# A fused FFN, gated delta attention and FFN: semaphores for GpSimd's drains, later statistics and bias, and k transposed by DMA

### What is the reference?

```python
# x: (8, 8192, 1024) float32; ln = layer norm without weights
ffn(h)  = h @ W.T + b + h @ (up_aux @ (lora_up @ (lora_down @ down_aux))).T
x = x + 0.5 * ffn(ln(x))
x = x + attn(ln(x))
x = x + 0.5 * ffn(ln(x))

# attn: 16 query heads, 4 key/value heads (each used by 4 query heads), D = 64
q, k, v = conv4(h @ Wq.T), conv4(h @ Wk.T), conv4(h @ Wv.T)   # causal, 4 taps, per channel
q, k    = l2norm(q), l2norm(k)
beta    = sigmoid(h @ Wbeta.T + b_beta)
gk      = -exp(A_log) * softplus(h @ Wgk.T + dt_bias)
for each token t:                                     # per head
    S = S * exp(gk[t])
    S = S + beta[t] * outer(k[t], v[t] - k[t] @ S)
    o[t] = q[t] @ S / sqrt(D)
y = (rmsnorm(o) * rms_w * silu(h @ Wgate.T)) @ Wproj.T
```

### What does the change do?

The two transposes of k on TensorE (with an identity, into PSUM) and ScalarE's copy of them into kt are gone; one DMA transpose from kvc into kt takes their place, behind the q1 taps of the SyncE queue. GpSimd's drains become semaphores that it raises and waits for itself. The statistics of tile m move on VectorE from ahead of the gate to the end of the period, GpSimd's rstd 1 from the end of a period to the next period behind DbS, its add_bias 1 behind the gk steps, ScalarE's normalize 1 behind raw kv, and the transpose of hT 1 behind the kv taps. In the prologue the order of the first loads, statistics and weight loads changes.

```diff
@@ pe_program
-            def k_transposes(n):
-                for blk in range(2):
-                    i = e.matmul(out=SBb[:, 768 + blk * 128:768 + (blk + 1) * 128],
-                                 lhsT=kvc[n % 2][:, blk * 128:(blk + 1) * 128],
-                                 rhs=ident[:, :], start=True, stop=True, is_transpose=True)
-                i.then_inc(s_kvtr, 1)
...
                     conv_q("cq0", a, 0)
-                    e.wait_ge(s_kvc, upto(a))
-                    e.wait_ge(s_U, 2 * upto(s))
-                    k_transposes(a)
...
                     e.wait_ge(s_U, 2 * s + 2)
-                    e.wait_ge(s_kt, upto(a))
                     s_second(s, 1)
@@ dve_program, prologue: stats of tile 0 moved behind the lt copies,
@@ the wait for ldc and the scaling of bgrow and rms moved behind wf
...
@@ dve_program, period
                 if live(q):
                     s_level(q, 5)
+                if live(a):
+                    gate_in("g0", a, 0)
...
+                if live(q):
+                    attn_of(q, 0)
+                    attn_of(q, 1)
+                if live(w):
+                    e.wait_ge(s_xb["3"], upto(w))
+                    residual("f20", w, 0)
+                if live(a):
+                    gate_in("g1", a, 1)
                 if live(m) and m > 0:
                     e.wait_ge(ldx[m % XB], 16 * (m // XB + 1))
                     for nh in range(2):
...
-                if live(a):
-                    gate_in("g0", a, 0)
...
-                if live(q):
-                    attn_of(q, 0)
-                    attn_of(q, 1)
-                if live(w):
-                    e.wait_ge(s_xb["3"], upto(w))
-                    residual("f20", w, 0)
-                if live(a):
-                    gate_in("g1", a, 1)
@@ act_program, period
-                if live(n1):
-                    normalize("1", n1)
                 if live(a):
                     if a >= 2:
                         e.wait_ge(s_halo, upto(a - 2))
                     raw_of("kv", a)
+                if live(n1):
+                    normalize("1", n1)
                 if live(q):
                     ee_of(q, 0)
...
-                    e.wait_ge(s_kvtr, upto(a))
-                    e.wait_ge(s_KV, upto(q))
-                    e.activation(out=kt[:, :], in_=SBb[:, 768:1024], func=Act.Copy).then_inc(s_kt, 1)
@@ gp_program, rstd
-                e.tensor_scalar(out=rs[k][:, 0:1], in0=mv[k][:, 1:2], scalar1=1e-5, scalar2=None, op0=Alu.add)
-                e.drain()
-                e.tensor_tensor(out=rs[k][:, 1:2], in0=rs[k][:, 0:1], in1=cst[:, 1:2], op=Alu.pow)
-                e.drain()
+                e.tensor_scalar(out=rs[k][:, 0:1], in0=mv[k][:, 1:2], scalar1=1e-5, scalar2=None,
+                                op0=Alu.add).then_inc(s_var[k], 1)
+                e.wait_ge(s_var[k], 2 * n + 1)
+                e.tensor_tensor(out=rs[k][:, 1:2], in0=rs[k][:, 0:1], in1=cst[:, 1:2],
+                                op=Alu.pow).then_inc(s_var[k], 1)
+                e.wait_ge(s_var[k], 2 * n + 2)
@@ gp_program, period: the drain ahead of DbS and the three of the gk steps
@@ become semaphores in the same way
...
                     e.tensor_tensor(out=DbS[:, :, :], in0=bm[:, :, :], in1=Dm[:, :, :], op=Alu.mult).then_inc(s_DbS, 1)
+                if live(n1) and n1 > 0:
+                    rstd("1", n1)
+                if live(q):
                     e.tensor_tensor(out=ik[:, :], in0=ssq[:, :],
...
                     gate_of(q, 1)
-                if live(n1):
-                    if n1 == 0:
-                        e.wait_ge(s_bias, 1)
-                    add_bias("1", n1)
                 if live(a):
                     e.wait_ge(s_zs, upto(a))
...
                     e.tensor_tensor(out=Rl[:, :, :], in0=over_heads(maskI[:, :]), in1=hh(gkl[:, :]),
                                     op=Alu.mult).then_inc(s_R, 1)
+                if live(n1):
+                    if n1 == 0:
+                        e.wait_ge(s_bias, 1)
+                    add_bias("1", n1)
...
-                if live(m):
+                if m == 0:
                     rstd("1", m)
                 if p == -2:
...
-                    e.wait_ge(ldwf[7], 16)
+                    e.wait_ge(s_hT["1"], 16)
                     weights("wqT", wq, ldq, C, 0, 512)
-                    weights("wqT", wq, ldq, C, 512, 512)
+                    weights("wqT", wq, ldq1, C, 512, 512)
@@ sp_program, period: hT 1 behind the kv taps, and
                     taps("q1", a)
+                    e.wait_ge(s_kvc, a + 1)
+                    e.wait_ge(s_KV, a)
+                    e.dma_start_transpose(out=kt[:, :, :], in_=kvc[a % 2][:, 0:256]).then_inc(s_kt, 16)
```

More of the change, by code:

```diff
@@ L173, in build_program @@
         kvc = [sb(f"kvc{i}", [128, 512], BF16) for i in range(2)]
-        kt = sb("kt", [128, 256], BF16)
+        kt = sb("kt", [128, 2, 128], BF16)
         qc = [sb(f"qc{i}", [128, 8, 128], BF16) for i in range(2)]
@@ L234, in build_program @@
         s_set = sem("s_set")
+        s_var = {k: sem("s_var" + k) for k in "123"}
+        s_bm, s_gkf, s_gkh, s_row = [sem(n) for n in ("s_bm", "s_gkf", "s_gkh", "s_row")]
         s_bias = sem("s_bias")
         ldb = sem("ldb")
+        ldq1 = sem("ldq1")
         ldwf = [sem(f"ldwf{i}") for i in range(8)]
@@ L282, in build_program @@
         stage2 = wg[:, :].bitcast(F32)
-        NLDC = 5
-        NLDM = 8
+        NLDC = 3
+        NLDM = 10
         FIRST = {"kv": 8, "q0": 0, "q1": 4}
@@ L569, in pe_program @@
                     if a == 0:
-                        e.wait_ge(ldq, 32)
+                        e.wait_ge(ldq1, 16)
                     feature_major("q1", a, wq, C, 4)
@@ L634, in dve_program @@
         def dve_program(e):
[L635 to L638, removed]
             e.memset(Sdec[:, :, :], 0.0)
@@ L642, in dve_program @@
             e.drain().then_inc(s_set, 1)
-            e.wait_ge(ldx[0], 16)
-            for nh in range(2):
-                e.bn_stats(out=st["1"][:, nh * 6:(nh + 1) * 6], in_=xr[0][:, nh * 512:(nh + 1) * 512])
-            e.drain()
-            e.bn_aggr(out=mv["1"][:, :], in_=st["1"][:, :]).then_inc(s_mv["1"], 1)
             for nh in range(2):
@@ L656, in dve_program @@
                 e.drain().then_inc(s_lt, 1)
+            e.wait_ge(ldx[0], 16)
+            for nh in range(2):
+                e.bn_stats(out=st["1"][:, nh * 6:(nh + 1) * 6], in_=xr[0][:, nh * 512:(nh + 1) * 512])
+            e.drain()
+            e.bn_aggr(out=mv["1"][:, :], in_=st["1"][:, :]).then_inc(s_mv["1"], 1)
             for cb in range(8):
@@ L665, in dve_program @@
                                            op0=Alu.mult, op1=Alu.add).then_inc(s_wf, 1)
+            e.wait_ge(ldc, 16 * NLDC)
+            e.wait_ge(s_negA, 1)
+            e.tensor_scalar_mul(out=bgrow[:, 8:12], in0=bgrow[:, 8:12], scalar1=-1.0)
+            e.tensor_scalar_mul(out=rms[:, :], in0=rms[:, :], scalar1=RMS_SCALE)
             e.wait_ge(ldb, 16)
@@ L788, in dve_program @@
                     s_level(q, 5)
[L789 to L798, removed]
                 if live(a):
@@ L813, in dve_program @@
                     gate_in("g1", a, 1)
+                if live(m) and m > 0:
+                    e.wait_ge(ldx[m % XB], 16 * (m // XB + 1))
+                    for nh in range(2):
+                        e.bn_stats(out=st["1"][:, nh * 6:(nh + 1) * 6], in_=xr[m % XB][:, nh * 512:(nh + 1) * 512])
+                    stats("1", m)
+                if p == -1:
+                    e.wait_ge(ldm, 16 * NLDM)
+                    e.tensor_tensor(out=dg[:, :, :], in0=id2[:, :].unsqueeze(1).broadcast_to((128, 48, 64)),
+                                    in1=cw[:, :].unsqueeze(2).broadcast_to((128, 48, 64)), op=Alu.mult)
+                    e.drain().then_inc(s_init, 1)
         def act_program(e):
@@ L981, in gp_program @@
                     e.wait_ge(s_b, upto(q))
-                    e.tensor_tensor(out=bm[:, :, :], in0=over_heads(maskN[:, :]), in1=hh(bb[q % 2][:, :]), op=Alu.mult)
-                    e.drain()
+                    e.tensor_tensor(out=bm[:, :, :], in0=over_heads(maskN[:, :]), in1=hh(bb[q % 2][:, :]),
+                                    op=Alu.mult).then_inc(s_bm, 1)
+                    e.wait_ge(s_bm, q + 1)
                     e.tensor_tensor(out=DbS[:, :, :], in0=bm[:, :, :], in1=Dm[:, :, :], op=Alu.mult).then_inc(s_DbS, 1)
+                if live(n1) and n1 > 0:
+                    rstd("1", n1)
+                if live(q):
                     e.tensor_tensor(out=ik[:, :], in0=ssq[:, :],
@@ L997, in gp_program @@
                     e.wait_ge(s_pb, upto(a - 1))
[L998 to L1001, removed]
+                    e.tensor_tensor(out=gkf[:, :], in0=zs[:, 0:4], in1=bgrow[:, 8:12],
+                                    op=Alu.mult).then_inc(s_gkf, 1)
+                    e.wait_ge(s_gkf, a + 1)
```

(21 more changed lines are left out.)

### Where does the old version spend its time?

One profiled execution on the slowest core, in us unless ns is written; L12 is line 12 of the kernel. 1 busy time (PEld: TensorE's weight loads), 2 busy tenths in 40 slices (PEclk: granted clock), 3 DMA queues, 4 the chain that ended last, 5 costly groups with the idle time before them and its releaser, 6 DMA issues.

```text
span 2077.3 us, 84360 instructions; the slowest of 8 cores (2065.5 to 2077.3 us)
## 1 busy us (share of the span) xinstructions
PE 1909.1 (92%) x30868; PEld 1314.5 (63%) x30868; DVE 1361.0 (66%) x2843; ACT 1140.5 (55%) x2178; POOL 1477.0 (71%) x2125
## 2 busy tenths in 40 slices
PE   3469999999999999999999999999999999999985
PEld 0356666666666666666666666666666666666652
DVE  4136767676776767677676767766676767677653
ACT  0235555656555555555556555655655565655541
POOL 2256777777777777777777777777777777777752
PEclk9779999999999999999999999999999999999997
DMA  9542343344334334333433433333333334434311
GB/s 204 92 89 54 94 100 84 79 99 99 78 91 99 89 74 99 99 78 90 99 92 77 98 95 84 84 100 88 84 96 98 81 83 100 98 78 92 89 48 46
DMA packets 292802, 187.11 MB, mean 90 GB/s; under 512 B 220314, under 2 KB 272666, under 8 KB 292400
## 3 DMA queue, kind: packets, MB, share of 16 engines
q1 hardware_dynamic: 285792, 174.05, 35.3%
q0 software_dynamic: 6608, 7.67, 2.7%
HBM read 53.95 MB, written 33.55 MB: 42 GB/s over the span
## 4 chain that ended last, share of the span: by engine, by line
PE 55%; DVE 15%; issue 12%; DVEq 5%; DMA 4%; SPq 3%; ACT 3%; POOL 1%; POOLq 1%; ACTq 1%
PE D L322 20%; PE D L333 18%; DVEq L683 3%; DVE attn L726 2%; PE D L342 2%; DVE xr L679 2%; PE PP L411 2%; DVE st L684 2%; DMA tapB<-raw 2%; DVEq L671 2%; DVE og L804 2%; DVE gr L691 1%; DVE Sbd L710 1%; PE O L468 1%; DVE st L792 1%
## 5 line engine op out<-in xcount | busy, mean ns | idle before, releaser
L322 PE MATMUL D<-wf,hT 128*128 128x512 bf16 x2048 | 492.8, 384 | 14.7 <-DMA hT<-hb 14.7
L679 DVE TENSOR_TENSOR xr<-xr,D 128x512 f32<-128x512 f32 x384 | 261.0, 680 | 181.0 <-PE D L322 179.5
L322 PEld LDWEIGHTS D<-wf,hT 128*128 128x128 bf16 x2048 | 184.1, 98 | 224.3 <-issue 39.8
L966 POOL TENSOR_TENSOR xr<-xr,biasb 128x1024 f32<-128x1024 f32 x128 | 301.6, 2356 | 4.7 <-ACT hb L824 4.6
L824 ACT ACTIVATE hb<-xr,rs 128x1024 bf16<-128x1024 f32 x192 | 236.7, 1233 | 98.3 <-POOL rs L961 98.1
L333 PE MATMUL D<-hTa,wq 128*128 128x128 bf16 x4096 | 263.5, 220 | 0.0
L333 PE MATMUL D<-hTa,wg 128*128 128x128 bf16 x4096 | 253.9, 221 | 0.0
L333 PEld LDWEIGHTS D<-hTa,wg 128*128 128x128 bf16 x4096 | 232.0, 99 | 19.3 <-issue 12.9
L322 PE MATMUL D<-wp,og 128*128 128x512 bf16 x1024 | 243.3, 381 | 0.0
L333 PEld LDWEIGHTS D<-hTa,wq 128*128 128x128 bf16 x4096 | 239.8, 99 | 4.1
L754 DVE SCALAR_TENSOR_TENSOR zs<-z,zl 128x4 f32<-128x4 f32 x64 | 132.2, 2065 | 157.0 <-ACT zl L883 157.0
(11 more groups left out here) (153 smaller groups left out, 4117.4 us busy)
## 6 DMA issues: line engine op xcount, KB each, us to landing
xr<-x SPq DMA_DIRECT2D x64, 512.0 KB, 3.5
out<-xr SPq DMA_DIRECT2D x64, 512.0 KB, 2.9
tapA<-raw SPq DMA_DIRECT2D x192, 65.5 KB, 2.0
tapB<-raw SPq DMA_DIRECT2D x192, 65.5 KB, 2.1
tapA<-raw SPq DMA_DIRECT2D x192, 65.4 KB, 2.1
tapB<-raw SPq DMA_DIRECT2D x192, 65.4 KB, 2.1
wp<-ffn_WT SPq DMA_DIRECT2D x4, 512.0 KB, 10.6
wg<-ffn_WT SPq DMA_DIRECT2D x4, 512.0 KB, 12.6
```

The source lines that it names most:

```text
L322: i = e.matmul(out=D[b][:, :], lhsT=act_T[:, cb, :], rhs=w[:, cb * C + nh * 512: cb * C + (nh + 1) * 512], start=(cb == 0), stop=(cb == 7))
L679: e.tensor_tensor(out=half, in0=half, in1=D[b][:, :], op=Alu.add).then_inc(s_dfree[b], 1)
L966: e.tensor_tensor(out=xr[n % XB][:, :], in0=xr[n % XB][:, :], in1=biasb[:, :], op=Alu.add).then_inc(s_xb[k], 1)
```

### What were the times without the change?

| | us |
|---|---|
| median of 3 runs | 2080.98 (2078.78 to 2276.67) |
| profiled execution, its own time | 2078.84 |
| its span, slowest core (3) | 2077.3 (cores: 2065.5 to 2077.3) |
| PE / DVE / ACT / POOL busy | 1909.1 / 1361.0 / 1140.5 / 1477.0 |
| PE busy in 0 to 55 us / in 55 to 110 us | 17.14 / 21.99 |
| PE busy in 1030 to 1060 us | 29.37 of 30.00, granted clock 1.00 |
| PE pair of k transposes, one in each of 64 periods: first and last start | 83.3 and 1994.2 |
| wg load (GpSimd): issued at, landed after | 35.37, 29.6 |
| wp load (GpSimd): issued at, landed after | 96.97, 17.8 |
| rstd 1 of one period, start of its first step to end of its third | 1014.66 to 1016.03 |
| bb (VectorE) of that period, which DbS needs | 1016.22 to 1016.68 |
| PE, first level of EE in that period (L411) | from 1020.72 |

### Did it help?

New time over old: 1.0061, so slower.

| | before | after |
|---|---|---|
| median, us | 2080.98 (2078.78 to 2276.67) | 2094.18 (2093.55 to 2097.62) |
| profiled execution, its own time / span | 2078.84 / 2077.3 (core 3) | 2096.8 / 2095.3 (core 0) |
| VectorE's first instruction (z) of period 0 / 3 / 63, us | 71.89 / 170.96 / 1981.07 | 72.33 / 163.21 / 1999.80 |
| mean period from 3 to 63, us | 30.17 | 30.61 |
| of it TensorE busy / not busy (203 to 1960 us) | 29.28 / 0.89 | 29.14 / 1.47 |

The changed kernel is slower: ratio 1.0061, 95% interval 1.0047 to 1.0075. In some executions the cores of one die ran at a lower granted clock and took longer (2276.67 us is such a one), and every ratio in this text leaves these out, so it can differ from the ratio of two medians.

What follows compares the result with a forecast made beforehand. TensorE was taken to bound the steady part, and at the start the chain through GpSimd that makes the first normalized rows. Terms: 2081 - 25 - 16 - 17 + 45 = 2068 us; predicted 2066 us, range 2022 to 2100.

Steps and rivals of the forecast that it cites:

- The collision: ScalarE, each of 64 periods: hb ahead of the first EE copy makes TensorE wait 0.5 to 1.0 us, costing 45 us.
- The start: Prologue, GpSimd: two gaps after drains that wait for its weight loads go, freeing 33 us, net gain about 25 us.
- The transposes of k: TensorE, steady part: transposes of k leave it, about 0.25 us a period, 16 us gained in all.
- Waiting for attn: TensorE, steady part: next tile's statistics move behind attn on VectorE, so of 20.3 us of waiting 17 us go.
- The strongest other side: Steady part: rstd runs earlier, nothing is paid there, time about 2025 us; chance of faster by over 2% 0.24.

### Why the prediction named the collision and still had the wrong sign

The main cause of the outcome: on ScalarE the change puts the activation that writes hb of the next tile (1.24 us) ahead of the copy of the first EE level, while it also makes that activation's inputs later, as GpSimd now computes them behind DbS. TensorE waited 66.9 us for that copy in 63 periods, where before it was never kept more than 0.6 us. With the two exchanged in the changed kernel, the time fell from 1.0061 to 0.9914 of the time before; with the late activation put alone into the kernel before (and its transpose behind the kv taps), that kernel took 1.0064.

The prediction was 2066 us (its terms add up to 2068), 0.7% faster, in a range of 2022 to 2100; measured were 2094.18 us, 0.6% slower. It set gains of 58 us (25 at the start, 16 from the transposes of k, 17 from waiting for attn) against 45 us for the collision. The runs show about 18 us of gains (the changed kernel without the collision takes 0.9914) against about 31 us for the collision (1.0061 less 0.9914), each to within some 6 us. So the step that failed is the size of the gains: the idle time and the work that go were counted as time won at nearly their full length, and other waits took their place. Step by step:

- **The collision** (hb pushes the EE copy back, TensorE waits 0.5 to 1.0 us a period, say 0.7, 45 us). The mechanism was right and the wait too short: 1.06 us a period, 66.9 us. The prediction's own steps add up to it. DbS ends at 1018.25; 0.5 us of slip, 1.4 of rstd, 1.23 of hb and 0.38 of the copy give 1021.76, which is 1.06 us behind the need at 1020.7. The prediction rounded this to 1021.5, 0.8 us, and then set 0.7. The steps themselves came close: DbS slipped by 0.28 us and not by half a microsecond, hb started 6.28 us behind TensorE's products of k, which is 1020.15 on the old clock where the prediction has 1020, and TensorE went on 0.15 us behind the end of the copy. In time, though, this wait cost less than the 45 us forecast: about 31.
- **The start** (33 us of GpSimd's standing still go, net 25 us). The gaps were what the prediction took them for: a drain waiting for GpSimd's own weight loads, and they were gone both in the changed kernel and in the kernel before with semaphores alone. But by period 3 the net was 7.8 us on the slowest cores and 13.3 us in the medians over the eight cores, and semaphores alone were worth 0.5% of the time, about 11 us. The first transposed rows of the second norm were issued 12.5 us earlier (55.31 against 67.78 us) and took 16.1 us to land instead of 3.2, until 71.4; the wg load, which the change had also put back to 42.37, landed at 71.2. TensorE's first projection began at 71.80 instead of 71.36. With the old order of the loads and semaphores alone, wg landed at 66.0, the rows at 66.6, and period 0 began 4.4 us earlier. This term misses by 12 to 17 us.
- **Waiting for attn** (20.3 us, of which 17 go). It fell to 0.6 us, and half of that was not the statistics: with k transposed by DMA alone it was 9.8 us. That the wait went is shown, that it bought time is not. With the statistics, the rstd and the activation put back to their old places in the changed kernel, 10.3 us of it returned and the kernel was as fast (0.9900) as with only the ScalarE exchange (0.9914). In both the longest steady wait is the one for the taps.
- **The transposes of k** (16 us less of TensorE). Done alone in the kernel before it gave 0.5%, about 11 us. It takes work from TensorE and brings a wait: the transpose of hb 3 now stands behind that of k in the same queue, and waiting for hT rose from 14.7 to 27.1 us in that kernel. The prediction had no term for this.
- **The strongest other side.** It was the way without the collision, at 2025 us. Without the collision the kernel took 2065.09. Beside the start, the waits that came up are the reason: waiting for taps was 31.1 us (13.4 before) and for hT 27.9 us (14.7 before).
- **A gain that was not foreseen.** TensorE had stood 11.8 us, 0.2 us at a time, ahead of the products of U and Kd, and after the change this wait is gone. The lines below show what it was.

The parts account for what is left: semaphores alone 0.9949 and k by DMA alone 0.9947 multiply to 0.9896, and the changed kernel without the collision measured 0.9914 (0.9888 to 0.9940). So the later statistics, the later bias and the new order of the first loads together brought nothing that can be measured beside these. None of the three was run by itself.

The later bias took away the wait ahead of the products of U and Kd. Before, VectorE's first zs instruction took 2.23 us in the median (0.16 at the shortest), after, 0.21 us, and 119 us of VectorE's busy time went. Timeline of the kernel before, 1051 to 1055 us: zs starts behind GpSimd's bias add and ends with it, U comes behind zs, and TensorE waits for U.

```profile
1051.10 2.35 POOL L966 TENSOR_TENSOR xr<-xr,biasb 128x1024 f32<-128x1024 f32 x1
...
1051.24 2.23 DVE L754 SCALAR_TENSOR_TENSOR zs<-z,zl 128x4 f32<-128x4 f32 x1 [2.41 <-ACT zl L883]
...
1053.47 0.41 DVE L703 TENSOR_TENSOR U<-SB,bb 64x256 bf16<-64x256 f32 x1
...
1054.24 0.25 PE L476 MATMUL SB<-U,Kd 64*64 64x64 bf16 x4 [0.20 <-issue]
```

Before, these products started 0.36 us behind the end of U in the median, which is also the least; after, 1.78 us behind it, without a wait. With semaphores alone or k by DMA alone the first zs still took 2.2 us, and 11.1 and 8.9 us of this wait were left. In the changed kernel with the old order of statistics, rstd and activation, but with the bias still late, it took 0.16 us and the wait was gone. With the late activation alone TensorE came later, zs took 1.4 us, and the wait was gone too. The profile names no releaser for most of this wait; the steady 0.36 us and these runs are what points to U.

The Trainium skill, page "SBUF — State Buffer", section "Who interferes with whom", says that a VectorE instruction with two SBUF inputs and a GpSimd instruction that reads SBUF share a port pair, and that the one that comes second waits for the whole of the other. The trace agrees: 1051.24 + 2.23 is 1053.47, and the bias add ends at 1053.45. What the 11.8 us were worth in time is open.

### What carries over to other kernels?

When work of the next tile is moved later on one engine, look at the first instruction behind its new place: if it makes the bounding engine's next input, the bounding engine waits in every period for as long as that input is now late. Here exchanging the two on ScalarE cost nothing. Add up the whole chain that feeds the moved instruction, on all engines, and do not round on the way. And a wait taken from the bounding engine is worth only the slack of the input that comes next: here 66 us of waiting bought about 31 us of time, as 20 us turned into waiting for taps.

### What did the runs show of the hardware?

- A drain on GpSimd does not end before the weight loads that GpSimd has issued have landed: in the kernel before, gaps of 17.58 and 15.67 us ended at 65.3 and 114.9 us, where wg landed at 65.0 (35.37 + 29.6) and wp at 114.7 (issued at 96.97). With semaphores in place of the drains both gaps were gone.
- A DMA transpose issued while such a casting weight load is under way lands about when the load issued before it lands, 3.1 us being usual without one: hTa issued at 55.31 landed at 71.4 with wg at 71.2 (changed kernel); issued at 55.26 it landed at 66.6 with wg at 66.0 (semaphores alone); hT issued at 103.71 landed at 117.4 with wp at 116.7 (changed kernel). From 56 to 70 us of the changed kernel the packets of GpSimd's loads took 99.1% of the time of the 16 DMA engines. Whether the transpose is held or only starved was not tried. The Trainium skill, page "DMA: Bandwidth & Descriptors", section "Queues, rings and completion order", says that a DMA engine goes round the queues that have work, packet by packet. No run here shows these turns, only what comes of them: 16.1 us for what takes 3.1 us alone.
- Two DMA transposes close behind each other in SyncE's queue: the second lands later. With the transpose of k put ahead of that of hb 3, the latter landed 4.34 us after its issue in the median, against 3.10 us before.
